# A TensorE program written as four looped passes, with eight slots for x

**Trace summary.** The page is one execution under the profiler, slowest core; times in us unless marked ns, Lnnn a source line. Parts: engine busy times, 40 slices in busy tenths (PEclk is TensorE's granted clock), DMA queues, the critical chain, the costliest instruction groups (busy, mean ns, idle before and its releaser), DMA issues.

```text
span 154.2 us, 5655 instructions
## 1 busy us (share of the span) xinstructions
PE 127.6 (83%) x2584; PEld 117.5 (76%) x2584; DVE 73.6 (48%) x178; ACT 70.1 (45%) x153; POOL 3.7 (2%) x10
## 2 busy tenths in 40 slices
PE   0399999869979995989979998999899989853850
PEld 0398999859869985979869897988789979753840
DVE  4044746444654663455455563646356373740320
ACT  3045366427471565345562654554633737332310
POOL 1000000000002000000001000000001000000010
PEclk9999999999999999999999999999999999998576
DMA  5999999999999999999999999999999999998305
GB/s 151 445 416 445 417 438 410 441 410 431 420 420 373 401 430 394 421 416 424 423 427 423 419 416 429 420 423 420 413 420 424 409 394 417 427 410 355 146 25 187
DMA packets 5543, 59.85 MB, mean 388 GB/s; under 512 B 592, under 2 KB 592, under 8 KB 1552
## 3 DMA queue, kind: packets, MB, share of 16 engines
q1 hardware_dynamic: 4752, 56.63, 88.3%
q0 software_dynamic: 768, 2.88, 4.8%
HBM read 28.31 MB, written 31.19 MB: 386 GB/s over the span
## 4 chain that ended last, share of the span: by engine, by line
PE 73%; issue 9%; DMA 7%; ACT 5%; DVE 2%; SPq 1%; POOLq 0%; DVEq 0%
PE gram_ps L170 36%; PE tr_ps L156 29%; PE tr_ps L183 9%; DMA tile_x<-in_x_dram 7%; ACT gram L222 2%; DVE pairs L239 2%; ACT gram L217 1%; ACT xT L208 1%; SPq L109 1%; POOLq L42 0%; DVEq L42 0%; DVEq L232 0%; POOLq L81 0%
## 5 line engine op out<-in xcount | busy, mean ns | idle before, releaser
L170 PE MATMUL gram_ps<-xT 128*53 128x52 f32 x2048 | 59.0, 214 | 7.6 <-issue 7.5
L170 PEld LDWEIGHTS gram_ps<-xT 128*53 128x53 f32 x2048 | 54.0, 129 | 13.6 <-issue 11.3
L156 PE MATMUL tr_ps<-ident,tile_x 128*128 128x128 f32 x432 | 56.9, 285 | 8.8 <-DMA tile_x<-in_x_dram 6.5
L156 PEld LDWEIGHTS tr_ps<-ident,tile_x 128*128 128x128 f32 x432 | 49.2, 146 | 11.1 <-issue 9.0
L208 ACT COPY xT<-tr_ps 128x512 f32<-128x512 f32 x64 | 39.2, 638 | 37.5 <-PE tr_ps L156 37.0
L208 DVE COPY xT<-tr_ps 128x384 f32<-128x384 f32 x64 | 34.4, 557 | 38.7 <-PE tr_ps L156 36.5
L217 ACT COPY gram<-gram_ps 117x416 f32<-117x416 f32 x16 | 8.1, 506 | 29.0 <-PE gram_ps L170 29.0
L183 PE MATMUL tr_ps<-ident,gram 117*128 117x117 f32 x104 | 15.7, 314 | 4.4 <-ACT xT L208 2.2
L217 DVE COPY gram<-gram_ps 117x416 f32<-117x416 f32 x16 | 9.5, 592 | 20.6 <-PE gram_ps L170 20.6
L222 DVE COPY gram<-gram_ps 26x416 f32<-26x416 f32 x32 | 18.7, 584 | 0.8
L183 PEld LDWEIGHTS tr_ps<-ident,gram 117*128 117x128 f32 x104 | 14.3, 212 | 5.8 <-issue 4.6
(11 more groups left out here) (1 smaller groups left out, 0.1 us busy)
## 6 DMA issues: line engine op xcount, KB each, us to landing
out_dram<-tile_x SPq DMA_DIRECT2D x16, 1728.0 KB, 47.8
tile_x<-in_x_dram SPq DMA_DIRECT2D x15, 1728.0 KB, 23.6
out_dram<-pairs POOLq DMA_DIRECT2D x4, 702.0 KB, 13.5
tile_x<-in_x_dram SPq DMA_DIRECT2D x1, 896.0 KB, 5.4
tile_x<-in_x_dram SPq DMA_DIRECT2D x1, 832.0 KB, 6.9
```

The lines of the kernel that those rows point to most:

```text
L156: last = nc.tensor.transpose(tr_ps[fill % 2][:, half, f - f0, :], tile_x[t % slots][:, f, :], ident[:])
L170: last = nc.tensor.matmul(gram_ps[u][HALF_ROW * h:HALF_ROW * h + half_rows, q, 0:half_cols], two.rearrange("p b f -> p (b f)")[:, 1:HALF * ...
```

**Old kernel.**

- Time, median of 3 runs: 155.71 us (154.54 to 158.93)
- The profiled execution's own time, its span: 156.05 us, 154.2 us
- PE busy, PEld busy: 127.6 us (83%), 117.5 us (76%), 2584 instructions each
- DVE busy, ACT busy: 73.6 us (48%), 70.1 us (45%)
- Chain that ended last: PE 73%, issue 9%, DMA 7%, ACT 5%, DVE 2%
- Moved by DMA: 59.85 MB, mean 388 GB/s
- DMA, busy tenths in 40 slices: 5999999999999999999999999999999999998305
- PE, busy tenths in 40 slices: 0399999869979995989979998999899989853850

**Computes.**

```python
# r_embeddings: (2048, 27, 128) float32
def _L0_rec_ref(embeddings):
    B = embeddings.shape[0]
    interactions = jnp.einsum('bfd,bgd->bfg', embeddings, embeddings)
    flat_interactions = interactions[:, _TRIU_I, _TRIU_J]   # np.triu_indices(27, k=1)
    flat_embeddings = embeddings.reshape(B, -1)
    return jnp.concatenate([flat_embeddings, flat_interactions], axis=1)
```

**Modification.** TensorE's program becomes a loop of two rounds around a loop of two passes. A pass holds four tiles, and i = 2r + p numbers the passes. The products of a tile and the turn are written once for all passes; the transposes of the next tile are written twice, for the slots of the first four tiles and for those of the last four, with a branch on p that picks one, and in the last place a branch on r. The turn of the group before stands in the first place of a pass under a branch on i. The waits of TensorE compare a semaphore with a value computed from i or r. The number of slots falls from 11 to 8, a slot being used twice; SyncE issues stores and loads in groups of four. The zeroing of the gaps is counted on gram_copied instead of a semaphore of its own, and the numbers of the fills are rearranged so that each pass has the same count: where the first pass has no turn, TensorE raises tr_copied itself. The programs of VectorE, ScalarE and GpSimd stay unrolled.

```diff
--- before.py
+++ after.py
@@ -12,7 +12,7 @@
 HALF_ROW = 64
 SUPER = 4
 BANK = 512
-X_SLOTS = 11
+X_SLOTS = 8
 
 
 def build(nc, x, out):
@@ -31,8 +31,11 @@
     gram_units = 2
     gram_unit = groups // gram_units
     assert gram_unit * HALF_ROW == 2 * BANK
-    slots = min(X_SLOTS, tiles)
-    late = tiles - slots
+    slots = X_SLOTS
+    rounds = tiles // slots
+    assert slots == 2 * SUPER and tiles == rounds * slots
+
+    fills = units * (SUPER + 1)
 
     tr_cut = [(feats * u + units - 1) // units for u in range(units + 1)]
     half_cut = [0, tr_cut[units // 2], feats]
@@ -57,25 +60,30 @@
 
         ident_zero = sem("ident_zero")
         consts_ready = sem("consts_ready")
-        gap_zeroed = sem("gap_zeroed")
         first_half = [sem(f"first_half{h}") for h in range(2)]
         x_loaded = [sem(f"x_loaded{s}") for s in range(slots)]
         x_stored = [sem(f"x_stored{s}") for s in range(slots)]
         tr_filled = sem("tr_filled")
         tr_copied = [sem(f"tr_copied{s}") for s in range(2)]
         gram_filled = sem("gram_filled")
+
         gram_copied = [sem(f"gram_copied{s}") for s in range(2)]
         block_copied = [sem(f"block_copied{n}") for n in range(2)]
         pairs_stored = [sem(f"pairs_stored{s}") for s in range(2)]
 
+
+
+        def pass_fill(m, u):
+            return u if m == 0 and u < 2 else units * (m + 1) + u
+
         def tr_fill(t, u):
-
-            turns = (t - 1) // SUPER if u >= 2 else (t - 2) // SUPER
-            return units * (t + max(0, turns)) + u
+            return u if t == 0 else units + fills * ((t - 1) // SUPER) + pass_fill((t - 1) % SUPER, u)
 
         def turn_fill(s, u):
-            last = s == supers - 1
-            return units * (tiles + s if last else SUPER * (s + 1) + 1 + s) + (0 if last else 2) + u
+            return units + (fills * (s + 1) + 2 if s + 1 < supers else fills * s + units * SUPER) + u
+
+        def filled(fill):
+            return fill + 1 if fill < units + 2 else fill + 1 - units
 
         def wait_fill_copied(eng, fill):
             eng.wait_ge(tr_copied[fill % 2], 2 * (fill // 2 + 1))
@@ -109,14 +117,14 @@
                 sp.dma_start(tile_x[0][:, f0:f1, :], x[0:P, f0:f1, :]).then_inc(first_half[h], 16)
             for t in range(1, slots):
                 load(t)
-            for t in range(late):
-                store(t)
-            for t in range(slots, tiles):
-                before = t - slots
-                sp.wait_ge(tr_filled, tr_fill(before, units - 1) + 1)
-                sp.wait_ge(x_stored[before], 16)
-                load(t)
-            for t in range(late, tiles):
+            for t0 in range(0, tiles - slots, SUPER):
+                for t in range(t0, t0 + SUPER):
+                    store(t)
+                for t in range(t0, t0 + SUPER):
+                    sp.wait_ge(tr_filled, filled(tr_fill(t, units - 1)))
+                    sp.wait_ge(x_stored[t % slots], 16 * (t // slots + 1))
+                    load(t + slots)
+            for t in range(tiles - slots, tiles):
                 store(t)
             for s in range(min(2, supers)):
                 sp.wait_ge(pairs_stored[s], 16 * ((supers - s + 1) // 2))
@@ -137,47 +145,48 @@
 
         @block.tensor
         def _(pe):
-            def wait_x(t, u):
-                if t == 0:
-                    pe.wait_ge(first_half[u // 2], 16)
-                elif u == 0:
-                    pe.wait_ge(x_loaded[t % slots], 16 * (t // slots) + (0 if t % slots == 0 else 16))
-
-            def wait_slot_free(fill):
+            def wait_slot_free(fill, i=0):
+
+                pe.wait_ge(tr_copied[fill % 2], fills * i + 2 * (fill // 2))
+
+            def transpose_unit(slot, u, fill, i=0):
                 if fill >= 2:
-                    wait_fill_copied(pe, fill - 2)
-
-            def transpose_unit(t, u):
-                fill = tr_fill(t, u)
-                wait_x(t, u)
-                wait_slot_free(fill)
+                    wait_slot_free(fill, i)
                 for half, (f0, f1) in enumerate(halves(u)):
                     for f in range(f0, f1):
-                        last = nc.tensor.transpose(tr_ps[fill % 2][:, half, f - f0, :], tile_x[t % slots][:, f, :],
-                                                   ident[:])
+                        last = nc.tensor.transpose(tr_ps[fill % 2][:, half, f - f0, :], tile_x[slot][:, f, :], ident[:])
                 last.then_inc(tr_filled, 1)
 
-            def gram_products(t, u):
-                if u == 0:
-                    for v in (units - 2, units - 1):
-                        wait_fill_copied(pe, tr_fill(t, v))
-                if t > 0:
-                    pe.wait_ge(gram_copied[u], t)
+            def transpose_next(slot, m, g, r, i):
+
+                if g == 0:
+
+                    pe.wait_ge(x_loaded[slot], 16 if slot == 0 else 16 * r + 16)
+                for u in (2 * g, 2 * g + 1):
+                    transpose_unit(slot, u, units + pass_fill(m, u), i)
+
+            def gram_products(m, g, i):
+                if g == 0:
+
+                    for u in (units - 2, units - 1):
+                        fill = (units + pass_fill(m - 1, u)) if m > 0 else u
+                        pe.wait_ge(tr_copied[fill % 2], fills * i + 2 * (fill // 2 + 1))
+                pe.wait_ge(gram_copied[g], SUPER * i + m + 1)
                 for q in range(gram_unit):
-                    b0 = (u * gram_unit + q) * GROUP
+                    b0 = (g * gram_unit + q) * GROUP
                     for h in range(GROUP // HALF):
-                        two = xT[t % 2][:, b0 + HALF * h:b0 + HALF * (h + 1), :]
-                        last = nc.tensor.matmul(gram_ps[u][HALF_ROW * h:HALF_ROW * h + half_rows, q, 0:half_cols],
+                        two = xT[m % 2][:, b0 + HALF * h:b0 + HALF * (h + 1), :]
+                        last = nc.tensor.matmul(gram_ps[g][HALF_ROW * h:HALF_ROW * h + half_rows, q, 0:half_cols],
                                                 two.rearrange("p b f -> p (b f)")[:, 1:HALF * feats],
                                                 two[:, :, 0:firsts], start=True, stop=True)
                 last.then_inc(gram_filled, 1)
 
-            def turn(s):
-                for u in range(gram_units):
-                    pe.wait_ge(gram_copied[u], SUPER * (s + 1))
+            def turn(first_fill, i, s):
+                for g in range(gram_units):
+                    pe.wait_ge(gram_copied[g], SUPER * s + SUPER + 1)
                 for u in range(units):
-                    fill = turn_fill(s, u)
-                    wait_slot_free(fill)
+                    fill = first_fill + u
+                    wait_slot_free(fill, i)
                     for f in range(turn_cut[u], turn_cut[u + 1]):
                         n = f - turn_cut[u]
                         last = nc.tensor.transpose(tr_ps[fill % 2][:, n // 4, n % 4, 0:used], gram[0:used, :, f],
@@ -185,25 +194,38 @@
                     last.then_inc(tr_filled, 1)
 
             pe.wait_ge(consts_ready, 1)
-            pe.wait_ge(gap_zeroed, 2)
             for u in range(units):
-                transpose_unit(0, u)
-            for t in range(tiles):
-                for u in range(gram_units):
-                    if t + 1 < tiles:
-                        for v in (2 * u, 2 * u + 1):
-                            transpose_unit(t + 1, v)
-                    if u == 0 and t > 0 and t % SUPER == 0:
-                        turn(t // SUPER - 1)
-                    gram_products(t, u)
-            turn(supers - 1)
+                pe.wait_ge(first_half[u // 2], 16)
+                transpose_unit(0, u, u)
+            with pe.Fori(0, rounds) as r:
+                with pe.Fori(0, 2) as p:
+                    i = r * 2 + p
+                    for m in range(SUPER):
+                        for g in range(gram_units):
+                            with pe.If(p == 0):
+                                transpose_next(m + 1, m, g, r, i)
+                            with pe.Else():
+                                if m + 1 < SUPER:
+                                    transpose_next(SUPER + m + 1, m, g, r, i)
+                                else:
+                                    with pe.If(r == 0):
+                                        transpose_next(0, m, g, r, i)
+                            if m == 0 and g == 0:
+                                with pe.If(i == 0):
+
+                                    for s in range(2):
+                                        pe.sem_inc(tr_copied[s], 2 * units // 2)
+                                with pe.Else():
+                                    turn(units + 2, i, i - 1)
+                            gram_products(m, g, i)
+            turn(turn_fill(supers - 1, 0), 0, supers - 1)
 
         def run_copies(eng, copy, me):
             def copy_transposes(t, u):
                 fill = tr_fill(t, u)
                 if u == 0 and t >= 2:
```

(4 more changed lines are left out.)

**Predicted.** TensorE's chain was taken to set the end, transfers a close second. About 9 us of gaps and 2.5 us of final turn won, less about 5 us in the first pass and perhaps 2 us for branches: net about 4.5, 151 us, range 146 to 180.

**Outcome.** Faster: a run takes 0.8% less time than it did.

The changed kernel takes 153.91 us (median of 12 runs, 153.39 to 154.11) against 155.57 us for the kernel before, measured beside it: a ratio of 0.992 (95% interval 0.989 to 0.995). It is faster by 0.8%, which is 1.3 us, or 1.7 us between the medians. The forecast was 151.0 us. The profiled execution has a span of 152.2 us against 154.2. Ratios compare executions of the usual, fast state alone: some executions, the profiled one of the run with the slots alone among them, were over 1.5% above the fastest of their kernel.

What follows compares the result with a forecast made beforehand.

Steps and rivals of the forecast that it cites:

- What the change removed: In the last three passes, the loop's code stays in the engine and they lose about 9 us of gaps.
- the price of the first pass: In the first pass, more code is read than run, which loses about 5 us more.
- the last turn: The final turn, 5.29 us on a lowered clock before, loses 2.5 us if the code stays.
- branches and computed waits: In TensorE's loop, branches and computed waits cost perhaps 2 us.
- a close second bound: Transfers at 425 GB/s need about 141 us for 59.85 MB, so the end can hardly come before 146.
- The rival: Code does not stay; every pass fetches six packets and jumps back wait, about 185 us; slower by over 2% had 0.39.

**Why the prediction was right in direction and wrong in size.**

The forecast was 151 us, 4.5 us less than before; 153.91 us were measured, 1.7 us less, an outcome (within 2%) to which it had given 0.13.

**What the change removed was right, though not all of it was gaps.** The forecast said that the code of the loop would stay in the engine and that the last three passes would lose about 9 us of gaps. Code fell from 20 packets to 6 in the DMA queue that brings instructions, the last of which begins at 50.91 us, and those passes became shorter by 3.1, 2.0 and 4.5 us, 9.6 us together. Gaps of issue are 6.1 us of that (7.6 us before, 1.5 after). TensorE's busy time fell by 1.6 us, as a unit of products cut by a gap takes longer (1.51 and 0.50 us at 91.81 us in the kernel before, 1.71 uncut), and the waits for ScalarE's copies ahead of the turns fell from 2.2 to 0.4 us.

**The step that failed is the price of the first pass.** It was put at about 5 us more, without a row behind it, and measured 8.9 us more (38.42 us for 29.51, tiles 0 to 3). This is the main cause of the outcome: with the start, the later passes and the last turn 11.8 us had been won, and the first pass took 8.9 of them back. Two things make up 8.7 of the 8.9 us:

- 6.1 us are gaps, 8.1 us for 2.0. TensorE waits at 17.85, 24.52, 31.43 and 36.93 us and goes on at 19.66, 26.52, 32.51 and 40.13, each time 2.2 to 2.6 us after a packet of code begins (17.23, 23.95, 30.09, 37.90): one packet every 6.0 to 7.6 us, with 4.4 to 4.9 us of work in between. A packet holds less work than it takes to bring the next, since the first pass also fetches the arms that it skips: from 26.52 to 31.43 us TensorE executed 192 products, transposes and weight loads, and the arms skipped there hold 54 more, together 246 of the about 258 instructions of a packet. The later passes run through the same kinds of branches and computed waits without such gaps. The slots are not the cause either: with the slots and the order of transfers changed alone, the kernel took 155.68 us beside 155.33. With the transposes written once instead of in two arms, 5 packets came and the gaps fell to 4.8 us. With the loads held back, so that the transfers moved 266 GB/s in that stretch instead of 412, they fell to 3.5 us. So most of the waiting is due to the loads and stores beside the packets.
- 2.6 us are work at a lower clock, which the forecast left out of this pass although it counted on the same thing at the end of the kernel. After the gap of 3.21 us, 19 products took 1.15 us (0.70 at a granted clock of 1.00, in the kernel with the loads held back), 14 transposes 3.18 us for 1.68 and the next products 2.37 for 1.71; from 41.30 to 46.80 us the granted clock was 0.58. That the pass would have been 2.6 us shorter without this is not shown, and one run speaks against it. With five transposes added in each of eight places, in branches that are never taken, the clock stayed at 1.00, the gaps were larger in sum, 10.5 us, none over 2.77, and the pass took 38.34 us: there TensorE waited 2.02 us for the packet that begins at 43.72 us. In the changed kernel the fifth packet begins at 44.78 us, so its code could be had from about 47.0 us (an estimate, from the 2.2 us at the other gaps), and the slowed TensorE came to it without waiting; a faster one would have waited for a part of what it saved. The packets pace this pass, and the clock's own share stays open. What makes the clock fall after one gap and not after another was not settled either: with the transposes written once it fell after a gap of 2.6 us, with the loads held back after one of 1.8.

**The last turn gave 1.6 us, not 2.5.** The forecast set the 5.29 us of this turn in the kernel before against 2.8 us for the same 26 transposes in earlier groups. But 2.8 us are only two pieces of a turn, with 20 of its transposes; between them it waits for VectorE's copies, as in the second pass of the kernel before:

```profile
44.19 1.05 PE tr_ps L183 x7
...
45.26 0.77 DVE pairs L239 x4
...
46.07 1.75 PE tr_ps L183 x13
```

So a turn at the usual pace takes 3.6 us, and the last one now takes 3.7. Nothing was won ahead of it: where the kernel before waited 1.68 us for code and had ScalarE's copies hidden behind that, it now waits 1.7 us for the copies.

**The branches and computed waits cost nothing that shows in the later passes.** The forecast allowed 2 us. In the second and third pass they stand among products and transposes without a gap, and these passes take 30.97 and 31.10 us. The kernel before without its gaps of issue (2.5 and 1.2 us) would have taken 31.5 and 31.9. Only at the jumps to the next pass are there gaps of 0.3 to 0.6 us, in a place where the kernel before waited 0.7 us for ScalarE's copies. With the transposes written once, where a branch stands directly ahead of a wait, the gaps of these passes were 2.5 us instead of 1.5; whether that is the reason was not tried.

**Some of it was luck.** The 2 us for branches were not spent, and the start came 0.6 us sooner, which nothing here explains: it lay between 11.5 and 12.3 us in all the kernels profiled. Without these two, the misses in the first pass and the last turn would have left no gain.

**The tail grew by 0.8 us.** From GpSimd's issue of the last store to the end it took 5.62 us for 4.79. The last 0.7 MB now start at 146.6 instead of 149.4 us, closer behind the last stores of x, and land after 5.2 us instead of 4.3; with the transposes written once they started at 146.2 us and landed after 5.1. In the trace their end trails off at some 20 GB/s. That the transfers are a close second bound was in the forecast; that they cause these 0.8 us was not tried.

**The rival was real, and near.** The forecast gave 0.39 to slower, mainly for the case that the code does not stay. It stayed here, and with some 100 instructions more (five never executed transposes in each of eight places: 7 packets, 154.16 us). With 14 such transposes in each place, 224 transposes and weight loads in all, it did not: 34 packets, waits of 7.0, 6.7 and 3.5 us at the jumps back, 200.64 us. The Trainium skill, "Runtime: NRT & Kernel Launch", section "Instruction fetch mechanics", says that a taken branch outside the fetched window stalls; the 200.64 us kernel agrees, with up to 6.97 us at one jump. "Advanced Engine Details and Errata" of the Trainium skill, section "ISA Cache", speaks of lines of 256 instructions, which agrees with 5,168 instructions in 20 packets. It gives TensorE 128 KB in lines of 16 KB, which would be eight lines (an estimate from that page), and also says that there are only two lines. Here a loop of about 1,570 instructions, 1,508 of them products, transposes and weight loads, stayed through four passes with 6 packets in all; the measurement decides against two.

**What to carry to other kernels.**

A loop on TensorE can take away the waiting for code, but its first pass has to fetch every instruction in the loop, skipped arms too, and waits for it most while the transfers are busy: count the packets in the queue of instructions and price the first pass by them. A lower clock between two packets may not add to that price, if a faster engine would only wait longer for the next one, as the two first passes of 38.3 and 38.4 us suggest. Read the gaps by pass rather than in total, as a total that hardly changes can hide a loss in one pass and a gain in three. And see how far the loop is from not staying: here some 100 more instructions moved the time by under 1 us, and some 250 more by 47.

**What the runs showed of the hardware.**

- Whether a loop's code stays was all or nothing at the two sizes tried: 7 packets in all with five unexecuted transposes in each of eight places, 34 with 14.
- The arms of a branch that are skipped are fetched too: between two waits for code, 192 executed products, transposes and weight loads and 54 skipped ones made up a packet of about 258.
- In the kernel whose code did not stay, the same fetches cost much less when the queues were nearly empty: the pass beside 29 GB/s took 28.93 us after a jump of 3.51 us, the two beside 412 and 418 GB/s took 41.3 and 44.2 us, at granted clocks of 0.92 and 0.91 instead of 1.00, and were followed by jumps of 6.97 and 6.69 us.
- A gap of 3.21 us was followed by 6.7 us of work at a granted clock between 0.50 and 0.70 of 2.4 GHz, mostly the lower level of 1.2 GHz, which took 2.6 us longer than at the usual pace; gaps of 2.77 us and less in another kernel left the clock at 1.00, but in a third, with the loads held back, a gap of 1.81 us was followed by 14 transposes in 2.94 us instead of 1.68.
